# Attention kernel: the copy of a unit's context moves from ScalarE to VectorE, and the left-out first-pass step moves with it

### What is the reference?

```python
q = (xn @ Wq.T + bq) * 8 ** -0.5      # 16 heads of 8
k = xn @ Wk.T                          # one head of 8
v = xn @ Wv.T + bv
scores = einsum('bthd,bsd->bhts', q, k)
ctx = einsum('bhts,bsd->bthd', softmax(scores, axis=-1), v)
x = x + ctx @ Wo.T + bo + ffn0(xn)
# then layer norm, linear attention of layer 1 and its ffn
```

### What does the change do?

The copy of a unit's context out of PSUM (128 x 512, float32) moves from ScalarE, ahead of its fourth exponential in turn 0 of the next unit, to VectorE, at the start of turn 1 of the next unit. The first-pass step that was left out in the second half of the last turn of each unit is now left out in the first half of turn 1 of the next unit instead. The first unit now has 32 steps in its turns, the following ones 31. The copy for the last unit stays on ScalarE.

```diff
-        def a_steps(n):
-
-            def upto(m):
-                return min(ALL_A, START_A + 2 * m - m // GROUPS)
-            return range(upto(n), upto(n + 1))
+        def order_a():
+
+            steps, a = [], START_A
+            for n in range(UNITS * GROUPS):
+                steps.append([None, None])
+                for half in range(2):
+                    pause = n > GROUPS and (n % GROUPS, half) == (1, 0)
+                    if a < ALL_A and not pause:
+                        steps[n][half] = a
+                        a += 1
+            return steps
+
+        a_order = order_a()
...
-            def take_ctx(i, par):
-                u = 2 * i + par
-                act.wait_ge(pv_done, GROUPS * (u + 1))
-                wait(act, ctx_stored[par], 16 * i)
-                nc.scalar.copy(ctx_raw[:, par, :], ps[:, 7, :]).then_inc(ctx_taken, 1)
+            def take_last_ctx():
+                act.wait_ge(pv_done, GROUPS * UNITS)
+                act.wait_ge(ctx_stored[1], 16 * (PAIRS - 1))
+                nc.scalar.copy(ctx_raw[:, 1, :], ps[:, 7, :]).then_inc(ctx_taken, 1)
...
                     for k in range(4):
-                        if k == 3 and g == 0 and not is_first(i):
-                            take_ctx(i - 1, 1)
-                        if k == 3 and g == GROUPS:
-                            take_ctx(i, 0)
                         act.wait_ge(b_scores, 4 * n + k + 1)
...
-            take_ctx(PAIRS - 1, 1)
+            take_last_ctx()
...
+            def take_ctx(i, par):
+                u = 2 * i + par
+                dve.wait_ge(pv_done, GROUPS * (u + 1))
+                wait(dve, ctx_stored[par], 16 * i)
+                nc.vector.tensor_copy(ctx_raw[:, par, :], ps[:, 7, :]).then_inc(ctx_taken, 1)
+
             def maxima(i):
                 for g in range(2 * GROUPS):
-                    for a in a_steps(2 * GROUPS * i + g):
+                    u, u_g = divmod(2 * GROUPS * i + g, GROUPS)
+                    if u and u_g == 1:
+                        take_ctx(*divmod(u - 1, 2))
+                    for a in a_order[2 * GROUPS * i + g]:
+                        if a is None:
+                            continue
                         max_step(a)
...
-                    steps = a_steps(2 * GROUPS * i + g)
+                    steps = a_order[2 * GROUPS * i + g]
                     for k in range(2):
                         b_score(i, g, k)
-                        if len(steps) > 0:
+                        if steps[0] is not None:
                             a_half(steps[0], k)
...
-                        if len(steps) > 1:
+                        if steps[1] is not None:
                             a_half(steps[1], k)
```

### What did one profiled run look like?

The page is one execution under the profiler, slowest core; times in us unless marked ns, Lnnn a source line. Parts: engine busy times, 40 slices in busy tenths (PEclk is TensorE's granted clock), DMA queues, the critical chain, the costliest instruction groups (busy, mean ns, idle before and its releaser), DMA issues.

```text
span 845.7 us, 17851 instructions
## 1 busy us (share of the span) xinstructions
PE 808.8 (96%) x7076; PEld 279.8 (33%) x7076; DVE 749.9 (89%) x913; ACT 687.4 (81%) x1258; POOL 187.6 (22%) x197
## 2 busy tenths in 40 slices
PE   8968999999999999999999999999999999989998
PEld 6523543222222222222222222222222233346665
DVE  7948788999999999999999999999999964798976
ACT  4733349999999999999999999999999988855762
POOL 3624662000110010001001000100010011387666
PEclk9989999999999999999999999999999999999999
DMA  4164120123041222304122330403132020111000
GB/s 140 49 137 102 54 60 26 25 50 69 15 102 29 51 51 63 65 19 96 33 52 51 63 66 16 97 13 74 42 73 45 9 79 26 42 47 41 25 26 26
DMA packets 38028, 45.43 MB, mean 54 GB/s; under 512 B 14580, under 2 KB 27124, under 8 KB 36408
## 3 DMA queue, kind: packets, MB, share of 16 engines
q1 hardware_dynamic: 37080, 42.51, 21.9%
q10 hardware_dynamic: 864, 1.77, 0.6%
HBM read 26.15 MB, written 13.63 MB: 47 GB/s over the span
## 4 chain that ended last, share of the span: by engine, by line
PE 67%; DVE 20%; SPq 4%; ACT 3%; POOL 2%; issue 2%; DMA 1%; POOLq 0%; DVEq 0%; ACTq 0%
PE ps L1357 28%; PE ps L1343 25%; DVE negmax L993 12%; PE ps L1186 5%; PE ps L1320 3%; PE ps L1198 2%; ACT probs L859 2%; PE ps L1457 2%; SPq L418 1%; DVE probs L939 1%; POOL arena L345 1%; DMA q_far<-arena 1%; POOL arena L648 1%; DVE arena L1109 1%; PE ps L1287 1%
## 5 line engine op out<-in xcount | busy, mean ns | idle before, releaser
L993 DVE TENSOR_REDUCE negmax<-ps 128x1 f32<-128x1024 f32 x512 | 587.3, 1214 | 45.1 <-PE ps L1320 44.9
L859 ACT ACTIVATE probs<-ps 128x512 f32<-128x512 f32 x1024 | 549.5, 595 | 35.0 <-PE ps L1343 12.7
L1357 PE MATMUL ps<-probs,v_st 128*32 128x256 f32 x4096 | 327.0, 391 | 10.5 <-ACT probs L859 10.4
L1343 PE MATMUL ps<-qb,kb 50*128 50x512 bf16 x1024 | 310.8, 381 | 0.2
L1320 PE MATMUL ps<-ka,qa 48*128 48x512 bf16 x980 | 300.5, 382 | 7.1 <-DMA ka<-k_far 4.9
L1357 PEld LDWEIGHTS ps<-probs,v_st 128*32 128x32 f32 x4096 | 80.7, 108 | 225.4 <-ACT probs L859 214.2
L1343 PEld LDWEIGHTS ps<-qb,kb 50*128 50x128 bf16 x1024 | 63.3, 93 | 211.7 <-ACT probs L859 193.2
L356 POOL CAST nm_parts<-nm_turned 128x32 bf16<-128x32 f32 x30 | 6.9, 229 | 480.9 <-DVE nm_turned L1002 480.9
L1186 PE MATMUL ps<-xnT,wT 128*128 128x512 f32 x192 | 93.8, 612 | 3.8 <-ACT arena L751 3.3
L648 POOL TENSOR_TENSOR arena<-arena 128x512 f32<-128x512 f32 x48 | 63.9, 1340 | 51.5 <-ACT arena L753 51.5
L1320 PEld LDWEIGHTS ps<-ka,qa 48*128 48x128 bf16 x980 | 57.7, 93 | 35.2 <-issue 17.1
(11 more groups left out here) (110 smaller groups left out, 438.3 us busy)
## 6 DMA issues: line engine op xcount, KB each, us to landing
qa<-q_near SPq DMA_DIRECT2D x16, 256.0 KB, 4.2
qb<-q_near SPq DMA_DIRECT2D x16, 256.0 KB, 4.4
v_st<-arena SPq DMA_DIRECT2D x16, 256.0 KB, 4.0
qb<-nm_parts SPq DMA_DIRECT2D x256, 1.0 KB, 1.7
c_scr<-ctx_raw SPq DMA_DIRECT2D x16, 256.0 KB, 2.0
xres<-_attn_hidden_states_dram SPq DMA_DIRECT2D x8, 256.0 KB, 7.3
q_near<-arena SPq DMA_DIRECT2D x32, 64.0 KB
q_far<-arena SPq DMA_DIRECT2D x32, 64.0 KB
```

The source lines that it names most:

```text
L859: nc.scalar.activation(probs[:, g % 2, k, :], ps[:, b_bank(g, k), :], ACT.Exp).then_inc(exp_done, 1)
L993: nc.vector.tensor_reduce(negmax[:, par, h // (HPG // 2), h % (HPG // 2), tt:tt + 1], ps[:, slot:slot + 2, :], AX.XY, ALU.max, negate=True ...
L1343: nc.tensor.matmul(ps[:, b_bank(g, k), :], kb[rows, par, kt * P:(kt + 1) * P], qb[rows, par, 4 * slot + k, :], start=True, stop=True).then ...
L1357: last = nc.tensor.matmul(ps[32 * q:32 * q + 32, 7, cols], v_st[:, par, kt, slot, :], probs[:, g % 2, q, cols], start=(u_g == 0 and half = ...
```

### What were the times without the change?

| | |
|---|---|
| median of 3 runs | 844.78 us (844.49 to 846.83) |
| the profiled execution, its own time | 847.51 us |
| its span | 845.7 us |
| TensorE busy (matmuls) | 808.8 us, 96% |
| VectorE busy | 749.9 us, 89% |
| ScalarE busy | 687.4 us, 81% |
| GpSimd busy | 187.6 us, 22% |
| granted TensorE clock, mean | 0.992 |

### What was expected?

The prediction took VectorE to bound the loop: its time without steps rises from 1.5 to about 1.95 us a boundary, and 15 x 0.45 = 6.8 us on 844.8 gives 852 us, range 848 to 857.

### Did it help?

The edit cost 1.2% of the run time.

The changed kernel took 856.0 us (median of 4 runs, 854.75 to 859.57) against 845.81 us for the kernel before (median of 4, 844.49 to 848.27): ratio 1.0122, 95% interval 1.0097 to 1.0148, so slower by about 10.2 us. The profiled execution took 854.75 us, with a span of 853.0 us and a mean granted clock of 0.992.

A forecast was written before the change was run, and what follows sets the result against it.

The forecast's parts named there:

- VectorE sets the pace: Where the change acts, VectorE was claimed to limit: first-pass maxima 1.147 us each, 35.71 us of work in a 37.20 us unit.
- leaving a step out shortens nothing on TensorE: At the left-out step, TensorE was claimed to gain nothing, since first-pass and second-pass matmuls start together; half turn 1.11 us.
- The next maximum comes 1.31 us behind the copy: In turn 1, value product and next scores wait for the copy: 1.25 us from product to maximum plus some 0.06 for the signal.
- The copy costs 0.65 us: Time the context copy was claimed to add on VectorE at each boundary, behind the last step; its length 0.69 us at most.
- Before, 1.5 us idle at a boundary: VectorE's idle time around a unit's end in the old kernel: 0.92 us at the left-out step, 0.57 us after ScalarE's copy.
- A unit lasts 37.20 us, and a maximum takes 1.147 us: Old kernel's loop: unit length with VectorE working 35.71 us, and mean first-pass maximum over 512 steps, one per half turn.
- ScalarE's relief is worth little: At the boundary ScalarE loses 0.59 us of copying, claimed to matter little as it works 35.18 of 37.20 us.
- The sum: Whole kernel: 15 boundaries at 0.45 us each, 6.8 us slower, giving 852 us; chance of slower 0.85.
- The way to a faster kernel that was named: TensorE and ScalarE set the unit; the vanished 0.67 us wait is kept at 15 boundaries: 835 us; chance of faster 0.10.

### Why was the prediction right, and where a term was off?

The main cause: VectorE sets the pace of this loop, and the change adds a copy of 0.50 us net to VectorE's chain in each unit (the stretch from one copy of a context to the next) without taking away any of its idle time. Over 13 units VectorE's work grew from 463.16 to 469.67 us and the stretch from 480.81 to 487.76 us, while the idle time stayed (17.65 and 18.09 us). With the copy alone given back to ScalarE the kernel took 848.11 us against 847.1 us for the kernel before on the same chip, ratio 1.0006; with the whole change (856.0 against 845.81 us) the ratio was 1.0122. With the copy on VectorE and the left-out step back in the last turn of the unit it was 1.0063 (851.83 us). So the copy's engine is what costs, and the new place of the left-out step, free by itself, doubles the cost: 0.29 us a unit without it and 0.57 with it, each over the same two units.

- "VectorE sets the pace": shown for the changed kernel. One more reduction on VectorE in the middle of a unit made each unit 1.12 us longer, which is what it takes there; the same reduction in the gap behind the copy made none longer. In the kernel before, TensorE's busy time in two units is the larger of the two (72.56 us against 71.28 of 73.95), yet its first-pass scores start 1.11 us apart only in the first part of a unit (430.24 to 441.30 us, ten steps) and then 1.13 us apart (443.62 to 448.14, four steps), which is VectorE's spacing. VectorE's hold was looser there, though: the reciprocal that every other unit has adds 0.40 us to VectorE's work and made its unit 0.13 us longer on average over 13 units (37.06 against 36.93 us), against 0.40 after the change (37.74 against 37.34). The Trainium skill, "Perfetto Trace Analysis", section "Identifying the Most-Contended Engine", says that matmul busy share is no good measure of the distance to the roofline, and that for VectorE and ScalarE the share of busy time is a fair one. This trace agrees: in those two units VectorE is busy for 96% and ScalarE for 94%, and TensorE's higher share, 98%, did not make it the engine that sets the pace.
- A first-pass matmul starts together with a second-pass one, so "leaving a step out shortens nothing on TensorE": right in effect. Moving the left-out step alone, with the copy on ScalarE, left the time as it was. First-pass and second-pass matmuls start within 0.01 us of each other (431.93 us for both).
- The next maximum comes 1.31 us behind the copy: a little low, 1.39 us at each of the 14 boundaries from 170.05 to 657.81 us. The signal from the copy's end to TensorE's product took 0.15 us (431.21 to 431.36), where 0.06 had been put in without a row for it.
- The copy costs 0.65 us: high; its instruction lasts 0.68 us, but it adds 0.50 us to VectorE's busy time. The instruction behind it starts some 0.6 us after it where one is ready (429.39 to 429.99), and one gap less at the boundary lets one maximum more start while the last one ends: moving the left-out step alone took 0.10 us a unit from VectorE's busy time (71.28 to 71.09 for two).
- Before, 1.5 us idle at a boundary: this was read at one boundary and is too high. Over 26 gaps at 13 boundaries it is 17.65 / 13 = 1.36 us, since every other unit, the one with the reciprocal, has 0.61 to 0.68 us where the one read had 0.92. With it, the loss a boundary was forecast as 1.95 - 1.5 = 0.45 us and measured as 0.50 + 1.39 - 1.36 = 0.53 us. That these are so near is in part luck: the copy was 0.15 us too high, and the old idle time 0.14 too high and the new gap 0.08 too low made up for it.
- A unit lasts 37.20 us, and a maximum takes 1.147 us: the stretch read was longer than a unit, which lasts 36.99 us on average, and in a row one maximum starts every 1.13 us. The sum used neither.
- "ScalarE's relief is worth little": right. It works 6.1 us less in 13 units and merely waits longer. TensorE's old wait of 0.67 us at the value product is gone, but a wait for the copy of 1.08 us stands in its place.
- The sum: 852 us was forecast, in a range of 848 to 857; 856.0 was measured, 10.2 us over the kernel before instead of 7. From the first maximum of the loop to the end the two traces differ by (853.0 - 131.4) - (845.7 - 132.8) = 8.7 us: 0.6 in the first unit, 6.95 in the next thirteen, 0.9 in the last two, 0.2 behind the loop. The remaining 1.5 us is no more than what runs of one kernel differ by (844.49 to 848.27), and the traces place it nowhere. The median lay 4.4 us over the unrounded forecast of 851.6: 1.0 since the kernel before came to 845.81 us over four runs and not 844.78, 1.9 in the span after the loop's first maximum (8.7 against 6.8), and the 1.5 that have no place.
- The way to a faster kernel that was named, TensorE and ScalarE setting the unit, needed VectorE to reach the copy without a backlog. It had one: the last value product of the unit ended at 429.75 us, the copy began at 430.52.

Not the whole loss is the copy's bare time. With the copy on VectorE but the left-out step back in the last turn of the unit, the kernel took 851.83 us. That order has a first-pass step queued behind the copy, which fills all but 0.26 us of the gap of 1.39; VectorE's idle time at a boundary is 1.03 us there instead of 1.40, each over the same two units.

### What carries over to other kernels?

Find the engine that sets the period, and count a change in that engine's time: work added to it, plus the gaps that it makes, less those that it fills. The smallest idle time does not name it: in two units of the kernel before TensorE was idle for 1.39 us and VectorE for 2.67, and still the period followed VectorE. Adding one instruction to the engine and reading the period does name it (1.12 us longer here). Where two engines are so close, a unit that happens to have more work on one of them tells the same without a run (the reciprocal: 0.13 us before, 0.40 after). The copy, which TensorE waited for, could not lie in the gap that this wait made; a reduction that nobody waited for could (1.12 us went in for nothing). When a copy moves onto the pacing engine, let independent work be queued behind it, so that the round trip through the waiting engine is covered (851.83 against 856.0 us here). A cadence is read over many periods: one boundary gave 1.5 us of idle time where the mean was 1.36.

The Trainium skill, "Perfetto Trace Analysis", section "Optimizing Scalar/DVE Operations", says that where VectorE is saturated, moving work to ScalarE may pay; this change went the other way, from an engine busy for 69.75 of 73.95 us to one busy for 71.28, and lost 0.53 us a unit.

### What did the runs show of the hardware?

The same copy out of PSUM, 128 x 512 in float32, took 586 ns on ScalarE and 680 ns on VectorE. The Trainium skill, "VectorE: DVE Perf Modes", section "The TRN2 errata", has 172 cycles and one an element at 1.2 GHz for ScalarE and 120 and one an element at 0.96 GHz for VectorE, which by an estimate from that page is 570 and 658 ns; both runs lie 3% above.

VectorE instructions in a row overlap in the records:

```profile
173.58 18.15 DVE L996 TENSOR_REDUCE negmax<-ps 128x1 f32<-128x1024 f32 x16
```

The reductions last 1.21 us each, but 16 of them take 18.15 us, so one starts every (18.15 - 1.21) / 15 = 1.13 us. What a reduction cost in the full stream was that spacing and not its duration: one more in the middle of a unit made the unit 1.12 us longer.
